# Routed rows are scattered one at a time: each scatter waits until the one in front of it has landed

## The chip, the cores and the metric

The kernel runs on one core of a Trainium2 chip. The metric is the device time of one execution in microseconds (us); the figure given for a kernel is the median of several runs.

The core has five engines with instruction streams of their own: TensorE (PE, matrix products and transposes into PSUM), VectorE (DVE), ScalarE (ACT), GpSimd (POOL) and SyncE (SP, which here only issues DMA transfers). They meet through semaphores: an instruction or a DMA adds to one when it is done, and another engine waits until it has reached a value. A DMA adds 16 when all of it has landed.

## The reference

The input `x` has 4 sequences of 1024 tokens with 128 features. One transformer block is computed, in float32:

```
mod = silu(c) @ wmod                        # six rows per sequence: shifts, scales, gates
h = layernorm(x) * (1 + ca) + sa
x = x + ga * attention(h)                   # 16 heads of 8, rotary positions, causal
h = layernorm(x) * (1 + cb) + sb
w = weights of the 2 best of 7 experts for each token, normalised to a sum of 1
x = x + gb * (shared(h) + sum over e of w[e] * expert_e(h))
```

`shared` and each `expert_e` are the same function with their own weights: `(silu(h @ g.T) * (h @ u.T)) @ d.T` with an inner width of 352.

## The kernel before

The attention takes the first 60% of the time and isn't touched. Behind it the kernel holds 4096 tokens as 32 tiles of 128 rows (`NT`), in two halves of 16 tiles (`GT`), and does the feed-forward part in two ways.

**Shared expert.** TensorE runs `gate_up(n)` and `down(n)` over 8 chunks of 512 tokens, for all tokens in order. Beside this, the router's logits are computed, and DVE works out for each half which two experts each token goes to, and which row of a sorted table it gets (`slot`; lines 1320 to 1397). The table `slot_rows_scratch` lies in DRAM and has 76 tiles of 128 rows (`ST`), 38 for each half (`STG`); every tile holds rows of one expert alone, padded with zero rows.

**Scatter.** POOL copies the tokens into the table with indirect DMAs (`scatter`, line 781): one call takes the 128 rows of a token tile (568 bytes each: 128 features, 7 weights, 7 targets) and writes each row to the table row that `slot` names. There are two calls for each tile, one for the best and one for the second expert, so 32 for each half and 64 in all. Each adds 16 to `s_scatter[half]`.

**Routed experts.** All engines then go through the table's 76 tiles in a software pipeline of slot steps. SP loads a tile into one of four buffers `srow` (line 638), TensorE transposes it (line 1828) and forms gate and up products (line 1840), ScalarE and DVE make the hidden values, TensorE multiplies by the down weights (line 1851), ScalarE scales the result into one of four buffers `y_s` (line 1093), and POOL scatters it to the tokens' places in `routed_results_scratch` with another indirect DMA (line 841). POOL also reads each tile's row weights and targets out of `srow` (lines 829 and 832), two steps ahead of TensorE's products; ScalarE waits for them (`s_meta`) before it writes `y_s`. It also waits until the result scatter four tiles earlier has landed, as the buffer is then free.

**The order around the change.** POOL's stream is written out by hand. It modulates the first half's rows, waits for the table's zero rows (`s_pad_out`) and for `slot`, and issues the first half's 32 scatters. It then waits for the second half's rows and slots, issues the first 8 scatters of the second half, and goes into the slot steps; the other 24 scatters stand one behind each of the first 24 steps (-2 to 21). A result scatter stands in a step from step 3 on.

SP waits for all 32 scatters of the first half (`s_scatter[0]`, line 630) before it loads the first tile of the table, and for all 32 of the second (line 648) before it loads tile 29. Ahead of this SP issues the routed experts' weight loads (lines 617 and 618), which wait for DVE to have split the weights two experts before. Loading runs up to four tiles ahead of TensorE, and needs TensorE's transpose and POOL's reading of the tile that was in the buffer. TensorE enters the slot steps when the shared expert is done.

At the end SP reads the routed results back in token order, and POOL and DVE add them to the stream; the last half's sums (lines 858 to 1540) come after the last tile.

The helper `needs(eng, semaphore, value)` emits a wait only if the value is above zero.

Of the kernel before, what the change touches and what calls it, by code (L numbers as in the profile page):

```python
# [56 lines left out]
TOP = 2  # L57
GRP = 2
GB = B // GRP
GT = NT // GRP  # L60
# [146 lines left out]
def adaln_block(nc, x_d, wq_d, wk_d, wv_d, wo_d, sw_g_d, sw_u_d, sw_d_d, wr_d, rb_d, c_d, wmod_d,  # L207
# [10 lines left out]
    with ctx:  # L218
# [3 lines left out]
        def sem(name):  # L222
            return ctx.enter_context(nc.semaphore(name))
# [227 lines left out]
        s_slot = sem("s_slot")  # L451
        s_expert = sem("s_expert")
        s_pad_out = sem("s_pad_out")
        s_scatter = [sem(f"s_scatter{g}") for g in range(GRP)]
# [70 lines left out]
        def needs(eng, semaphore, value):  # L525

            if not (isinstance(value, int) and value <= 0):
                eng.wait_ge(semaphore, value)
# [149 lines left out]
        def _(pool):  # L678
# [102 lines left out]
            def scatter(k, t):  # L781
                nc.gpsimd.indirect_dma_start(slot_d, bass.IndirectOffsetOnAxis(ap=slot[:, k, t:t + 1], axis=0),  # L782
                                             rows[:, t, :], None).then_inc(s_scatter[t // GT], 16)
# [15 lines left out]

            pool.wait_ge(s_rows, GC)  # L800
            pool.wait_ge(s_pad_out, 16)
            for k in range(TOP):
                pool.wait_ge(s_slot, k + 1)
                for t in range(GT):
                    scatter(k, t)


            pool.wait_ge(s_rows_second, NC - GC)
# [1 line left out]
            def scatter_second(n):  # L810
                k, t = n // GT, GT + n % GT
                if n % GT == 0:
                    pool.wait_ge(s_slot, TOP + k + 1)
                scatter(k, t)

            ahead = 8
            for n in range(ahead):
                scatter_second(n)
# [25 lines left out]
            for s in range(-2, 2 * SU):  # L844
                slot_step(0, s)
                if ahead + s + 2 < TOP * GT:
                    scatter_second(ahead + s + 2)
# [14 lines left out]
        def _(act):  # L862
# [76 lines left out]
            def keep_above(x):  # L939
                _, _, n, h, rows = RING_PIECES[x]  # L940
                room_above(ABOVE[TAKEN[x]])
                ring_written(act, x)
                nc.scalar.activation(above[:, h, rows[0] - CG:rows[-1] - CG + 1, :],
                                     ps[:, ring_bank(x), 0:len(rows) * DW].rearrange("p (q w) -> p q w", w=DW), ACT.Relu).then_inc(s_above, 1)
# [162 lines left out]
        def _(dve):  # L1107
# [111 lines left out]
            def ring_item(x):  # L1219

                _, kind, n, h, what = RING_PIECES[x]
                m, bank = n % 3, ring_bank(x)
                if kind in BY_ACT:
# [320 lines left out]
        def _(pe):  # L1544
# [58 lines left out]

            def ring_write(x):
                _, kind, n, h, what = RING_PIECES[x]
                m, bank = n % 3, ring_bank(x)
                ring_taken(pe, x - RING)
# [317 lines left out]
```

## Time and profile before

| | before |
|---|---|
| median of 3 runs | 798.21 us (798.06 to 799.09) |
| the profiled execution's own time | 799.28 us |
| its span in the profile | 797.6 us |
| PE busy | 689.5 us (86%) |
| DVE busy | 573.5 us (72%) |
| ACT busy | 545.3 us (68%) |
| POOL busy | 341.8 us (43%) |
| scatters of routed rows (line 782) | 64, 64.1 us busy on POOL |
| scatters of results (line 841) | 76, 76.2 us busy on POOL |

How to read it: the profiled execution is one run with the recorder on, and its span runs from its first to its last instruction. Busy time counts instructions that do work; waits, branches and the issuing of plain DMAs are not counted. An indirect DMA of POOL counts as busy while POOL writes its descriptors; the rows move and land after that. The shares are means over the whole span, in which attention, shared expert and routed experts follow on one another, so that what bounds a stage is read from that stage alone. Times in the rows below are from the start of the span.

### The profile page before, as it was taken

How to read it: one execution, taken by the hardware profiler on the slowest of the kernel's cores; microseconds unless marked ns; L12 is line 12 of the kernel's file. 1: busy time of each engine (PE TensorE's matmuls, PEld its weight loads, DVE VectorE, ACT ScalarE, POOL GpSimd, SP SyncE). 2: the span in 40 equal slices, each digit the busy share in tenths (PEclk: the TensorE clock that was granted, in tenths of full speed). 3: DMA queues.
4: the chain of work that ended last, by engine and by line, in shares of the span. 5: the costliest groups of instructions: out<-in, count | busy, mean ns of one | idle time of the engine just before them, and what ended most of it. 6: DMA issues, size and time to landing. Idle time of an engine off the chain costs nothing.

```text
span 797.6 us, 18080 instructions
## 1 busy us (share of the span) xinstructions
PE 689.5 (86%) x5304; PEld 395.0 (50%) x5304; DVE 573.5 (72%) x2042; ACT 545.3 (68%) x1013; POOL 341.8 (43%) x551
## 2 busy tenths in 40 slices
PE   2987899999999999999999987578879989999970
PEld 1543123333333333333333434567668979999960
DVE  5797889999999999999999833575763323333543
ACT  2785269889899888988988688544325646666640
POOL 1367614232322322222322123237547887666652
PEclk9998569999999999999999998589999999999995
DMA  9245021111111111111110089103223322223425
GB/s 259 84 164 210 1 73 47 41 29 27 47 46 48 47 34 31 33 46 46 48 43 8 1 151 197 33 22 92 61 80 80 80 79 80 66 67 102 133 87 158
DMA packets 64760, 59.46 MB, mean 75 GB/s; under 512 B 10798, under 2 KB 52398, under 8 KB 64668
## 3 DMA queue, kind: packets, MB, share of 16 engines
q1 hardware_dynamic: 58924, 46.85, 22.8%
q0 software_dynamic: 4480, 9.64, 3.3%
q10 hardware_dynamic: 1264, 1.84, 0.7%
q8 instruction: 46, 0.75, 0.4%
q14 instruction: 46, 0.38, 0.2%
HBM read 33.57 MB, written 24.33 MB: 73 GB/s over the span
## 4 chain that ended last, share of the span: by engine, by line
PE 58%; DVE 18%; ACT 9%; issue 8%; DMA 3%; POOL 2%; SPq 1%; ACTq 1%; POOLq 0%; DVEq 0%
PE ps L1655 13%; PE ps L1599 10%; PE ps L1840 8%; PE ps L1678 7%; PE ps L1851 5%; DVE junk L1235 5%; ACT probs L970 5%; PE ps L1861 2%; PE ps L1633 2%; PE ps L1747 2%; PE ps L1755 2%; DVE junk L1207 2%; DMA routed_results_scratch<-y_s,s_dest 1%; POOL slot_rows_scratch L782 1%; DVE rot L1190 1%
## 5 line engine op out<-in xcount | busy, mean ns | idle before, releaser
L970 ACT ACTIVATE probs<-ps 128x1024 f32<-128x1024 f32 (+1 forms) x320 | 285.4, 941 | 34.5 <-PE ps L1678 32.1
L1207 DVE CUSTOM_DVE_ANT_0 junk<-ps,tri 128x512 f32<-128x512 f32 (+3 forms) x512 | 218.6, 488 | 13.9 <-PE ps L1599 11.6
L1599 PE MATMUL ps<-ka,qa 61*128 61x256 bf16 (+3 forms) x788 | 186.9, 325 | 9.9 <-DVE rowmax L1207 2.8
L775 POOL TENSOR_SCALAR_AFFINE_SELECT probs<-probs 128x512 f32<-128x512 f32 x128 | 79.7, 634 | 191.9 <-ACT probs L970 191.9
L1655 PE MATMUL ps<-probs,v 128*32 128x512 f32 (+3 forms) x1536 | 157.7, 498 | 1.3 <-POOL probs L775 1.1
L1678 PE MATMUL ps<-qa,ka 64*128 64x512 bf16 (+3 forms) x768 | 144.3, 331 | 7.7 <-ACT probs L970 5.6
L1599 PEld LDWEIGHTS ps<-ka,qa 61*128 61x128 bf16 x788 | 52.9, 95 | 159.9 <-DVE rowmax L1207 80.8
L841 POOL DMA_INDIRECT routed_results_scratch<-y_s,s_dest x76 | 76.2, 1003 | 41.8 <-issue 34.6
L782 POOL DMA_INDIRECT slot_rows_scratch<-rows,slot x64 | 64.1, 1001 | 55.7 <-DVE slot L1390 37.6
L1240 DVE TENSOR_REDUCE leftmax<-ps 128x1 f32<-128x512 f32 x120 | 78.4, 686 | 8.5 <-PE ps L1599 8.5
L1529 DVE TENSOR_TENSOR hid_s<-sg,ps 128x352 f32<-128x352 f32 x76 | 39.6, 521 | 41.2 <-ACT sg L1084 40.7
L1851 PE MATMUL ps<-wd,hidT 128*128 (+1 forms) x456 | 64.5, 277 | 4.6 <-ACT hidT L1102 4.4
L1522 DVE TENSOR_TENSOR h_lo<-ps,h_hi 128x128 fp32r<-128x128 f32 x76 | 22.2, 292 | 63.8 <-ACT h_hi L1077 63.1
L1851 PEld LDWEIGHTS ps<-wd,hidT 128*128 128x128 f32 (+1 forms) x456 | 59.5, 190 | 8.2 <-issue 7.8
L1655 PEld LDWEIGHTS ps<-probs,v 128*32 128x32 f32 x1536 | 33.8, 108 | 54.4 <-issue 49.7
L1678 PEld LDWEIGHTS ps<-qa,ka 64*128 64x128 bf16 x768 | 42.5, 94 | 33.5 <-ACT probs L970 21.1
L1084 ACT ACTIVATE sg<-ps 128x352 f32<-128x352 f32 x76 | 35.2, 464 | 29.4 <-PE ps L1840 28.2
L1093 ACT ACTIVATE y_s<-ps,s_weight 128x128 f32<-128x128 f32 x76 | 27.9, 367 | 38.1 <-PE ps L1851 21.9
L1235 DVE CUSTOM_DVE_ANT_0 junk<-ps,above 128x256 f32<-128x256 f32 x136 | 49.3, 419 | 0.0
L749 POOL TENSOR_TENSOR mrest<-mneg,mparts 32x128 f32<-32x128 f32 x16 | 6.7, 417 | 92.6 <-ACT mparts L933 92.6
L1840 PE MATMUL ps<-w_hi,h_hi 128*128 x152 | 44.6, 375 | 1.6 <-issue 1.6
L1207 DVE DVE_READ_ACCUMULATOR2_ANT rowmax<- 128x1 f32 x512 | 42.9, 84 | 0.1
(195 smaller groups left out, 1170.0 us busy)
## 6 DMA issues: line engine op xcount, KB each, us to landing
slot_rows_scratch<-cst SPq DMA_DIRECT2D x1, 5396.0 KB, 34.9
srow<-slot_rows_scratch SPq DMA_DIRECT2D x76, 71.0 KB
k_parts_scratch<-qk_parts SPq DMA_DIRECT2D x12, 320.0 KB, 2.7
ka<-k_parts_scratch SPq DMA_DIRECT2D x32, 120.0 KB
q_parts_scratch<-qk_parts SPq DMA_DIRECT2D x12, 256.0 KB, 2.6
qa<-q_parts_scratch SPq DMA_DIRECT2D x32, 96.0 KB
ka<-k_parts_scratch SPq DMA_DIRECT2D x32, 80.0 KB
xs<-in_x SPq DMA_DIRECT2D x4, 512.0 KB, 9.9
```

The source lines that it names most:

```text
L775: nc.gpsimd.affine_select(out=p, in_=p, compare_op=ALU.is_ge, fill=0.0, base=0, pattern=[[0, HQ], [1, T]], channel_multiplier=-1).then_inc ...
L782: nc.gpsimd.indirect_dma_start(slot_d, bass.IndirectOffsetOnAxis(ap=slot[:, k, t:t + 1], axis=0), rows[:, t, :], None).then_inc(s_scatter[ ...
L841: nc.gpsimd.indirect_dma_start(y_d, bass.IndirectOffsetOnAxis(ap=s_dest[:, d:d + 1], axis=0), y_s[:, j, :], None).then_inc(s_y_out[j], 16)
L970: nc.scalar.activation(probs[(n * NS + s) % 4][:, 2 * h:2 * h + 2, 0:UNTIL[s] - FROM[s]], ps[:, 2 * h:2 * h + 2, FROM[s]:UNTIL[s]], ACT.Ex ...
L1207: last = V.tensor_tensor_reduce(out=junk[:, bank - 5, at:at + w], in0=ps[:, bank, at:at + w], in1=tri[:, CH - w:CH], scale=1.0, scalar=LOW ...
L1235: last = V.tensor_tensor_reduce(out=junk[:, bank - 5, cols], in0=ps[:, bank, cols], in1=above[:, h, q - CG, :], scale=1.0, scalar=LOW, op0 ...
L1240: last = V.reduce_max(leftmax[m][:, row, q - CG:q - CG + 1], ps[:, bank, :], AX.X)
L1599: last = MM(ps[:, bank, at:at + w], qa[m][g0:g0 + KS, c0 + q * T:c0 + (q + 1) * T], ka[m][g0:g0 + KS, d0 + k0:d0 + k0 + w], start=True, st ...
L1655: last = MM(ps[VW * h:VW * (h + 1), 4, q0:CH], v4[m][:, k, h, :], probs[(n * NS + s) % 4][:, h, p0:p0 + CH - q0], start=begins, stop=ends ...
L1678: last = MM(ps[:, 2 * pair + g, at:at + CH - q0], ka[m][g * HG:(g + 1) * HG, pair * KW + kb * T:pair * KW + (kb + 1) * T], qa[m][g * HG:(g ...
L1840: last = MM(ps[:, 1 + 2 * t2 + g, 0:NI], ht[:, t2, :], wt[:, bass.ds(e, 1), g, :], start=(k == 0), stop=(k == 2))
L1851: last = MM(ps[:, 6, 0:D], hidT[0:w, t2, c, :], wd[0:w, bass.ds(e, 1), c, :], start=(c == 0), stop=(c == len(IC) - 1))
```

## The change

Each scatter is issued only when all scatters in front of it in the same half have landed: before call x of a half POOL waits until `s_scatter[half]` has reached 16 x. Call 0 needs zero and gets no wait. The first half's two loops are written as one. Calls, their order, their data and all other engines' streams are as before.

```diff
             pool.wait_ge(s_rows, GC)
             pool.wait_ge(s_pad_out, 16)
-            for k in range(TOP):
-                pool.wait_ge(s_slot, k + 1)
-                for t in range(GT):
-                    scatter(k, t)
+            for x in range(TOP * GT):
+                k, t = divmod(x, GT)
+                if t == 0:
+                    pool.wait_ge(s_slot, k + 1)
+
+                needs(pool, s_scatter[0], 16 * x)
+                scatter(k, t)
 
 
             pool.wait_ge(s_rows_second, NC - GC)
...
                 k, t = n // GT, GT + n % GT
                 if n % GT == 0:
                     pool.wait_ge(s_slot, TOP + k + 1)
+                needs(pool, s_scatter[1], 16 * n)
                 scatter(k, t)
```

## Rows read from the trace of the kernel before

**Rows 1.** Stretches: length, busy PE, PEld, DVE, ACT, POOL, PE clock, DMA share, GB/s.
```profile
530.00:573.00 43.00, 34.53 (x225) 29.31 (x224) 27.59 (x61) 20.13 (x34) 32.48 (x32) 1.00 0.26 80
...
628.00:661.00 33.00, 30.16 (x201) 25.77 (x200) 10.28 (x25) 16.37 (x61) 27.54 (x49) 1.00 0.29 78
661.00:774.00 113.00, 109.87 (x813) 105.95 (x811) 47.75 (x111) 73.02 (x256) 73.10 (x155) 1.00 0.31 91
```

**Rows 2.** POOL in order of time: start, duration, instruction [idle before, what ended it].
```profile
530.11 1.21 POOL L782 DMA_INDIRECT slot_rows_scratch<-rows,slot  x1 [23.77 <-DVE slot L1390]
531.62 0.96 POOL L782 DMA_INDIRECT slot_rows_scratch<-rows,slot  x1 [0.30 <-issue]
...
570.71 1.33 POOL L782 DMA_INDIRECT slot_rows_scratch<-rows,slot  x1 [0.30 <-issue]
585.83 0.95 POOL L782 DMA_INDIRECT slot_rows_scratch<-rows,slot  x1 [13.79 <-DVE slot L1390]
```

**Rows 3.** The scatter's line by itself: durations in ns, and us from issue to landing.
```profile
L782 POOL DMA_INDIRECT slot_rows_scratch<-rows,slot x64: 952/961/1351, 530.1 to 657.3; - x64
...
DMA to landing us min/median/max: 2.3/2.4/3.6
```

**Rows 4.** SP in order of time (its first row load), and what SP waited for longest.
```profile
589.53 50.08 SPq L638 DMA_DIRECT2D srow<-slot_rows_scratch  x22
...
SPq L617 <- DVE w_lo L1422: 86.1, 5, 42.4
```

**Rows 5.** Chain of waits, 596 to 680 us: start, length, TensorE's gate and up products.
```profile
599.52 1.23 PE ps L1840 x6
...
611.59 1.06 PE ps L1840 x6
...
613.75 0.97 PE ps L1840 x6
```

**Rows 6.** POOL in order of time again, in the slot steps.
```profile
607.45 0.97 POOL L782 DMA_INDIRECT slot_rows_scratch<-rows,slot  x1 [0.30 <-ACT y_s L1093]
...
608.91 1.00 POOL L841 DMA_INDIRECT routed_results_scratch<-y_s,s_dest  x1 [0.16 <-issue]
610.22 0.97 POOL L782 DMA_INDIRECT slot_rows_scratch<-rows,slot  x1 [0.30 <-issue]
...
657.29 0.95 POOL L782 DMA_INDIRECT slot_rows_scratch<-rows,slot  x1 [0.30 <-issue]
```

**Rows 7.** Who waited for whom, 596 to 680 us: us in total, times, longest.
```profile
ACT y_s L1093 <- DMA routed_results_scratch<-y_s,s_dest: 14.3, 11, 2.1
```

**Rows 8.** In order of time: what released a DMA of POOL, and one that followed.
```profile
584.87 0.17 DVE L1390 CAST slot<-slot_f 128x16 int32<-128x16 f32 x1
...
671.81 0.37 ACT L1093 ACTIVATE y_s<-ps,s_weight 128x128 f32<-128x128 f32 x1 [0.31 <-PE ps L1851]
...
672.96 1.00 POOL L841 DMA_INDIRECT routed_results_scratch<-y_s,s_dest  x1 [0.75 <-issue]
```

**Rows 9.** Chain of waits: landings of result scatters, and SP behind the last one.
```profile
653.21 2.87 DMA routed_results_scratch<-y_s,s_dest
...
774.81 2.22 DMA routed_results_scratch<-y_s,s_dest
777.05 0.03 SPq L658
```

**Rows 10.** Chain of waits: two pieces of the shared expert, six matmuls each.
```profile
517.96 2.87 PE ps L1747 x6
...
526.99 1.62 PE ps L1747 x6
```

**Rows 11.** Stretches of 5 us, with columns as in rows 1.
```profile
515.00:520.00 5.00, 2.04 (x5) 1.45 (x6) 4.57 (x16) 0.55 (x2) 0.00 (x0) 0.50 0.00 0
...
525.00:530.00 5.00, 4.04 (x25) 3.13 (x24) 4.45 (x23) 1.19 (x2) 0.00 (x0) 1.00 0.00 0
```

## The prediction

> **What bounds the kernel now.** I read the busy slices and the stretches first, then POOL in order of time, then the chain of waits, then who waits for whom. The stretches [rows 1] show TensorE nearly always busy behind the attention: 34.53 of 43 us while the first half's scatters go out, and 109.87 of 113 us from 661 to 774 us. So a change that only concerns POOL must first use up slack before it costs anything, and the question is where that slack lies.
>
> POOL in order of time [rows 2] shows the first half: 32 scatters from 530.11 to 570.71 us, each beginning 0.30 us behind the end of the one in front, about 1.3 us from start to start. POOL then idles until 585.83 us, when the second half's slots are ready. The scatter's own view [rows 3] has the price of one landing: 2.3 at least, 2.4 in the median, 3.6 us at most, from the issue. Now two or three are in flight at once and nobody waits for a single one. SP, which loads the sorted rows only when all 32 have landed, is not held by them either: its first load goes out at 589.53 us, some 16 us after the last landing (570.71 + 2.4 = 573.1), since it waited for DVE's weight parts before that [rows 4]. TensorE's first routed tile begins at 599.52 us [rows 5]. That is the slack of the first half.
>
> The second half has less. Its first 8 scatters go out ahead of POOL's slot steps, and the other 24 one per step. From 607.45 to 657.29 us a POOL step is scatter, two small operations, result scatter: 18 steps in 49.84 us, 2.77 us each [rows 6]. TensorE's tile takes 2.16 us (611.59 to 613.75) [rows 5]. So in this stretch POOL is the slower one; ScalarE waited 14.3 us, in 11 places, for result scatters to free `y_s` [rows 7]. Only after 657.29 us, with scatters over, does POOL catch up and TensorE set the pace again. The last scatter of the second half is therefore on the path: what delays it delays the end, as the 113 us of TensorE's work behind it [rows 1] have no gap to take the delay in.
>
> **The change.** It adds no operation but 62 waits (31 in each half; the first scatter of each half needs zero and gets none). It takes no wait away. I cost one period, p, from start of a scatter to start of the next:
> - Landing: 2.4 us, the median [rows 3]. Below 2.3 none was seen.
> - Landing to release: 0.02 us, from the last result scatter (774.81 + 2.22 = 777.03) to SP's instruction that waited for it at 777.05 us [rows 9].
> - Release to start: between scatters that wait for nothing the gap is 0.30 us [rows 2], the low bound. A DMA that POOL issues out of a wait starts later: the slots were written at 584.87 + 0.17 = 585.04 and the scatter began at 585.83, 0.79 us [rows 2, 8]; a result was written at 671.81 + 0.37 = 672.18 and its scatter began at 672.96, 0.78 us [rows 8]. The new waits are of this kind: the sequencer stands at the wait and hands nothing to the engine. I take 0.78, which already holds a semaphore's way, so the 0.02 is not added.
>
> p = 2.4 + 0.78 = 3.18 us. Bounds: 2.3 + 0.30 = 2.6 below; above, the slower landing of a result scatter in the crowded stretch, 2.87 [rows 9], with 0.79: 3.66. A stall below 1.3 us would need a landing that beats every one seen, so nothing is gained here.
>
> The Trainium skill ("DMA: Bandwidth & Descriptors", section "Anatomy of one DMA — SWDGE (gpsimd) path") fits a transfer of POOL as 2.0 us fixed plus its bytes over 436 GB/s; for 128 rows of 568 bytes that is 2.17 us, an estimate, against the measured 2.4. With it p would be 2.95 and the time about 14 us less than my sum; the measured landing decides. The same section says that a wait on a semaphore is served by the issuing sequencer before dispatch, which fits the 0.78 us above; no run here yet shows it for a scatter behind a scatter.
>
> First half: scatter 31 starts at 530.11 + 31p = 628.7 us instead of 570.71. All slack is gone: the second half's slots have been ready since 585 us, and the first of its scatters follows 1.26 us later (its 0.96 and the gap of 0.30, [rows 2]) without a wait, at 531.37 + 31p = 629.9. Queued behind it on POOL are 7 more scatters and only then the first slot step, which writes the row weights and targets; ScalarE waits for these with its first result. SP's first load moves to about 631, so TensorE can start some tiles near 636 and then stands, with ScalarE, until POOL's first step near 631 + 7p = 653. That early start is worth nothing: POOL decides.
>
> Second half: its last scatter is 31 periods after the first. In the steps before any result scatter (5 of them) the other work of a step is below p, so the period is p. In the 19 steps with a result scatter, the step's own 2.77 us [rows 6] compete with p. The landing is over at 2.4 us, when the result scatter has just ended (1.46 + 1.00 = 2.46, from 607.45 to 608.91 and its own 1.00 [rows 6, 8]), and then the 0.78 us follow. So p again, not 2.77; if the start-up is hidden beneath the result scatter, 2.77.
>
> Sum: last scatter at 531.37 + 62p = 531.37 + 197.2 = 728.5 us instead of 657.29: 71.2 us later. From there on both kernels do the same: the four `y_s` buffers hold TensorE to the same lead over POOL, and catch-up and tail are the same work. Against the profiled execution's own 799.28 us this is 870.5; that execution is 1.07 us above the median of the runs shown, so 869.4 there. The longest landings, 3.6 us [rows 3], are few, and I add 0.6 us for them. Predicted: 870.
>
> **Rivals.**
> - A, the interleaved steps stay at 2.77 us because the wait is over when POOL comes to it. For: landing (2.4) and end of the result scatter (2.46) nearly coincide. Against: the 0.78 us of start-up come behind the release. Time: 43 periods of 3.18 and 19 of 2.77 make 189.4, less 125.9 (657.29 - 531.37): 63.4 more, 862.
> - B, no start-up: p = 2.6 and 2.77 in the 19 steps. 43 x 2.6 + 52.6 - 125.9 = 38.5 more, 837. Against: every DMA of POOL behind a wait in [rows 8].
> - C, slower landings: 2.87 us under the row loads and results, p = 3.66: 62 x 3.66 - 125.9 = 101 more, 899. For: result scatters and row loads share the queues in the 19 steps. Against: the first half has only weight loads beside it, and 2.4 holds there [rows 3].
> - E, a cold TensorE. It will stand for much of 597 to 653 us, and a piece of six matmuls took 2.87 us at the low clock against 1.62 at the full one [rows 10, 11], 1.77 times. A tile of 2.16 us would be 3.83, above p, and 19 steps would cost 0.65 more each: 12 us, 882. Against: by then TensorE would be the busy one, and in 525 to 530 us it was back at full clock [rows 11]. The Trainium skill's clock page ("TensorE: Matmul & The Clock Gate", section "HAM oscillation — how this bites in real kernels") tells of short bursts between waits for DMAs that each begin cold; the trace agrees so far as 515 to 520 us, with 2.04 us busy of 5, ran at the low clock [rows 11].
> - D, not slower: the first half's 16 us before SP's first load, and POOL's idle 13.8 us behind it, swallow the waits. With the interleaved steps at 2.77, the last scatter comes no later than 657.29 if 531.37 + 43p + 52.6 is no more than that: p at most 1.70 us. It would need landings of 1.4 us with the small gap; a lone result scatter, with nothing else on its queue, still took 2.22 [rows 9]. Then the time stays at 798; a gain would need p below even that and something to use it, which I can't see.
>
> **How the numbers follow.** Forecast 0.60, with its own range 862 to 880; A 0.14; B 0.08; C 0.09; E 0.06; D 0.03. The range 842 to 897 leaves out most of B, the end of C and D, about 0.13. What can be told from no change is about 0.2%, 1.6 us: slower takes all cases but D, 0.97; D goes to the same, 0.02, and faster, 0.01.
>
> **What would show it.** In the changed profile the scatters' median distance in the first half should be near 3.2 us, with idle time before each that ends on a landing of `slot_rows_scratch`; SP's first row load near 631; the first result scatter near 630 + 12p + 1.5 = 670; the last scatter near 728; and 113 us of routed tiles at full clock behind it. A distance near 2.6 is B, 2.77 in the interleaved steps alone is A, ScalarE waiting for TensorE there at a low clock is E. I am wrong in the main if the last scatter is late by 71 us and the end is not: then TensorE had slack behind it that I don't see.

## The result, and the profile after

The changed kernel takes 846.2 us in the median (843.9 to 847.7 over 8 runs), the kernel before 798.1 us beside it: a ratio of 1.060, with a 95% interval from 1.058 to 1.062. It is slower by 48 us, and so within the stated range (842 to 897). But it lies outside the forecast's own 862 to 880, and two thirds of the forecast 72 us came. The profiled execution took 842.66 us, 3.5 us below its median, with a span of 841.0 us; against the profiled execution before (799.28) that is 43.4 us more.

POOL of the changed kernel in order of time, with columns as in [rows 2]:

```profile
527.95 1.21 POOL L782 DMA_INDIRECT slot_rows_scratch<-rows,slot  x1 [23.30 <-DVE slot L1394]
...
549.85 0.96 POOL L782 DMA_INDIRECT slot_rows_scratch<-rows,slot  x1 [1.62 <-DMA slot_rows_scratch<-rows,slot]
552.43 0.96 POOL L782 DMA_INDIRECT slot_rows_scratch<-rows,slot  x1 [1.61 <-DMA slot_rows_scratch<-rows,slot]
...
564.42 0.96 POOL L782 DMA_INDIRECT slot_rows_scratch<-rows,slot  x1 [2.89 <-DMA slot_rows_scratch<-rows,slot]
...
572.66 0.96 POOL L782 DMA_INDIRECT slot_rows_scratch<-rows,slot  x1 [2.10 <-DMA slot_rows_scratch<-rows,slot]
...
611.68 0.96 POOL L782 DMA_INDIRECT slot_rows_scratch<-rows,slot  x1 [1.58 <-DMA slot_rows_scratch<-rows,slot]
612.94 0.96 POOL L782 DMA_INDIRECT slot_rows_scratch<-rows,slot  x1 [0.30 <-issue]
...
645.70 1.00 POOL L782 DMA_INDIRECT slot_rows_scratch<-rows,slot  x1 [2.88 <-DMA slot_rows_scratch<-rows,slot]
...
647.20 1.00 POOL L845 DMA_INDIRECT routed_results_scratch<-y_s,s_dest  x1 [0.16 <-issue]
648.50 0.97 POOL L782 DMA_INDIRECT slot_rows_scratch<-rows,slot  x1 [0.30 <-issue]
...
700.13 0.96 POOL L782 DMA_INDIRECT slot_rows_scratch<-rows,slot  x1 [0.30 <-issue]
```

Four things show. Ahead of each scatter of the first half POOL now stands idle, 1.6 us as a rule, until the one in front has landed, and the undisturbed distance from scatter to scatter is 2.55 to 2.58 us (549.85 to 552.43), not 3.2. A few landings are slow: idle times of 2.9 us (564.42, 645.70). The first scatter of the second half needs no wait and follows 1.26 us behind (611.68, 612.94). In the slot steps the distance is mostly what it was, 2.77 to 2.80 us (645.70 to 648.50), since the landing is over when POOL comes to it.

The scatter's own view has the landing, as in [rows 3], and the view of who waited for whom has the new wait in total (us, times, longest):

```profile
L782 POOL DMA_INDIRECT slot_rows_scratch<-rows,slot x64: 956/960/1462, 527.9 to 700.1; - x64
...
DMA to landing us min/median/max: 2.3/2.3/4.0
```

```profile
POOL slot_rows_scratch L782 <- DMA slot_rows_scratch<-rows,slot: 74.6, 48, 2.9
```

So 48 of the 62 waits held POOL. SP in order of time and the stretches, as in [rows 4] and [rows 1]:

```profile
614.00 23.99 SPq L638 DMA_DIRECT2D srow<-slot_rows_scratch  x7
```

```profile
597.00:629.00 32.00, 7.41 (x34) 6.43 (x34) 2.64 (x7) 2.71 (x9) 12.02 (x14) 0.63 0.14 39
629.00:645.00 16.00, 10.38 (x60) 10.00 (x61) 2.73 (x7) 5.73 (x20) 7.15 (x16) 0.68 0.22 51
...
672.00:705.00 33.00, 28.71 (x183) 23.83 (x182) 8.94 (x22) 15.18 (x58) 27.02 (x50) 1.00 0.29 78
...
715.00:817.00 102.00, 99.52 (x737) 96.12 (x734) 43.95 (x102) 65.88 (x230) 64.03 (x134) 1.00 0.31 92
```

SP's first row load goes out at 614.00 us, when the first half's last scatter has landed (611.68 + 2.3); in the kernel before it went out at 589.53 us, some 16 us behind the last landing. TensorE has 7.41 us of work in the 32 us from 597 to 629 us: the time is lost there and in the 16 us behind, waiting for POOL. From 715 us on it is full, as before.

The account, from scatter to scatter: first half, 31 distances in 611.68 - 527.95 = 83.7 us, 2.70 on average; 1.26; then 12 in 645.70 - 612.94 = 32.8 us, 2.73; then 19 in 700.13 - 645.70 = 54.4 us, 2.86. From the first to the last scatter that is 172.2 us, against 657.29 - 530.11 = 127.2 before: 45.0 more. From the last scatter to the end of the span it is 140.9 us against 140.3. The first scatter started 2.2 us earlier in this execution (527.95 for 530.11); 45.0 + 0.6 - 2.2 is the 43.4 us between the two profiles. Where the 45.0 us arise: the first half's distances take 43.1 us more (they took 40.6), of which 13.9 go into the idle time that POOL had ahead of the second half's slots; the next 12 take 15.9 more (they took 16.9); the last 19 take the same in all (54.6 before, 2.07 of them a wait for the first result).

### The profile page after: what moved, and what is told of

It reads as the page before. It is cut to its first block and busy times, and to the rows that moved or that the text cites. A ratio compares the mean times of both kernels' runs of the same rounds, so it can differ in the third digit from the quotient of the medians.

```text
span 841.0 us, 18082 instructions
## 1 busy us (share of the span) xinstructions
PE 695.9 (83%) x5304; PEld 398.9 (47%) x5304; DVE 573.7 (68%) x2042; ACT 545.3 (65%) x1013; POOL 341.5 (41%) x551
## 5 line engine op out<-in xcount | busy, mean ns | idle before, releaser
L1211 DVE CUSTOM_DVE_ANT_0 junk<-ps,tri 128x512 f32<-128x512 f32 (+3 forms) x512 | 218.6, 488 | 13.9 <-PE ps L1603 11.6
L1855 PE MATMUL ps<-wd,hidT 128*128 (+1 forms) x456 | 66.9, 284 | 10.5 <-ACT hidT L1106 10.3
L1855 PEld LDWEIGHTS ps<-wd,hidT 128*128 128x128 f32 (+1 forms) x456 | 61.3, 196 | 15.4 <-issue 15.3
L1659 PEld LDWEIGHTS ps<-probs,v 128*32 128x32 f32 x1536 | 33.8, 108 | 54.4 <-issue 49.7
L1832 PE MATMUL ps<-eye,srow 128*128 128x128 f32 x76 | 21.8, 287 | 32.4 <-DMA srow<-slot_rows_scratch 31.7
L1844 PE MATMUL ps<-w_hi,h_hi 128*128 x152 | 46.4, 387 | 1.7 <-issue 1.7
```

The costliest lines, as they stand in the source:

```text
L1211: last = V.tensor_tensor_reduce(out=junk[:, bank - 5, at:at + w], in0=ps[:, bank, at:at + w], in1=tri[:, CH - w:CH], scale=1.0, scalar=LOW ...
L1659: last = MM(ps[VW * h:VW * (h + 1), 4, q0:CH], v4[m][:, k, h, :], probs[(n * NS + s) % 4][:, h, p0:p0 + CH - q0], start=begins, stop=ends ...
L1844: last = MM(ps[:, 1 + 2 * t2 + g, 0:NI], ht[:, t2, :], wt[:, bass.ds(e, 1), g, :], start=(k == 0), stop=(k == 2))
L1855: last = MM(ps[:, 6, 0:D], hidT[0:w, t2, c, :], wd[0:w, bass.ds(e, 1), c, :], start=(c == 0), stop=(c == len(IC) - 1))
```

## The experiments

**Which half costs what.** Two kernels, each with the waits of one half alone.

```diff
# first half only: in scatter_second
-                needs(pool, s_scatter[1], 16 * n)
# second half only: in the first half's loop
-                needs(pool, s_scatter[0], 16 * x)
```

> Only the first half's 31 waits are left in; the second half's scatters go out as in the kernel before. Theory 1 (the end hangs on POOL's last scatter): 31 periods of 2.70 us instead of 1.31 make the first half end 43 us later, of which the 14 us that POOL stood idle for the second half's slots are slack, so the second half starts 29 us later, and about 2 us of that are taken up by POOL's idle time before its first result scatter: 27 us more than before, about 825. Rival (TensorE's first tile decides, which SP's weight loads hold until 589 us anyway): the first half's end moves from 573 to 616 us, 17 us past the first tile: at most 817.

> Only the second half's 31 waits are left in. Theory 1: the 12 periods up to the first result scatter are 2.7 instead of 1.4 us, 16 us more, less the 2 us idle; the 19 interleaved steps are 2.77 to 2.87 us as they were, at most 2 us more: 14 to 16 us, about 813. With the first half's 27 us it should add up to some 43 to 45 us. Rival (the 24 waits among the slot steps are what costs, 0.4 us each, and the 8 ahead of them are hidden): 10 us, about 808, with longer interleaved steps.

Measured: the first half alone 827.1 us, ratio 1.035 (1.034 to 1.037), 28.4 us more than before; the second alone 816.4 us, ratio 1.022 (1.020 to 1.024), 17.7 us more. Together 46.1, against 48.1 for both. So the costs add, and the first half costs 28 and not the 19 us of the rival. POOL of the first kernel in order of time, and below it POOL's first result scatter in the kernel before:

```profile
614.21 0.96 POOL L782 DMA_INDIRECT slot_rows_scratch<-rows,slot  x1 [1.58 <-DMA slot_rows_scratch<-rows,slot]
615.48 0.96 POOL L782 DMA_INDIRECT slot_rows_scratch<-rows,slot  x1 [0.30 <-issue]
...
633.29 1.00 POOL L844 DMA_INDIRECT routed_results_scratch<-y_s,s_dest  x1 [0.16 <-issue]
634.60 0.97 POOL L782 DMA_INDIRECT slot_rows_scratch<-rows,slot  x1 [0.30 <-issue]
...
684.46 0.96 POOL L782 DMA_INDIRECT slot_rows_scratch<-rows,slot  x1 [0.30 <-ACT y_s L1096]
```

```profile
606.14 1.00 POOL L841 DMA_INDIRECT routed_results_scratch<-y_s,s_dest  x1 [2.07 <-issue]
```

The second half starts at 615.48 instead of 585.83 us, 29.7 later, and its 18 steps from 634.60 to 684.46 take 2.77 us each, exactly as before. SP's first row load moves in this kernel too, to 616.53 us, 27.0 later, so the time alone would not tell POOL from TensorE's first tile. But POOL no longer waits for the first result (0.16 us idle at 633.29, where it was 2.07 at 606.14), so no tile holds it up; and in the second kernel SP's first row load stays at 589.23 us, and the time still grows by 17.7 us.

The first kernel also bears on the cold clock (rival E). In this kernel TensorE idled at the low clock until 615 us and ran its first tiles at it, as the stretches show:

```profile
600.00:615.00 15.00, 0.00 (x0) 0.00 (x0) 0.00 (x0) 0.00 (x0) 5.57 (x6) 0.50 0.09 29
615.00:625.00 10.00, 4.77 (x15) 4.14 (x16) 1.30 (x4) 1.19 (x4) 7.56 (x9) 0.50 0.32 88
625.00:630.00 5.00, 5.00 (x32) 4.78 (x31) 1.63 (x4) 2.91 (x10) 4.48 (x12) 0.83 0.32 83
630.00:635.00 5.00, 5.00 (x40) 4.92 (x40) 2.15 (x5) 3.30 (x13) 4.20 (x9) 1.00 0.41 105
```

Yet POOL's steps were not held up by it; once busy, TensorE was at the full clock from 630 us on. In the changed kernel the low clock reaches into the steps with result scatters, and two of their distances (from 648.50 to 651.28 and on to 654.05) are 2.78 and 2.77 us all the same:

```profile
650.00:655.00 5.00, 4.43 (x18) 4.42 (x19) 1.10 (x3) 2.16 (x10) 4.23 (x6) 0.50 0.31 84
```

```profile
651.28 0.97 POOL L782 DMA_INDIRECT slot_rows_scratch<-rows,slot  x1 [0.30 <-issue]
654.05 0.96 POOL L782 DMA_INDIRECT slot_rows_scratch<-rows,slot  x1 [0.30 <-issue]
```

The second kernel missed the expected 14 to 16 us by 2. Its POOL shows 12 distances in 32.25 us (585.70 to 617.95), 2.69 each, and 19 in 56.0 us (617.95 to 673.95), 2.95 each, where at most 2.87 was expected:

```profile
617.95 1.00 POOL L782 DMA_INDIRECT slot_rows_scratch<-rows,slot  x1 [1.29 <-DMA slot_rows_scratch<-rows,slot]
...
667.08 0.97 POOL L782 DMA_INDIRECT slot_rows_scratch<-rows,slot  x1 [0.30 <-issue]
671.17 0.97 POOL L782 DMA_INDIRECT slot_rows_scratch<-rows,slot  x1 [1.63 <-DMA slot_rows_scratch<-rows,slot]
673.95 0.96 POOL L782 DMA_INDIRECT slot_rows_scratch<-rows,slot  x1 [0.30 <-issue]
```

Most steps stay at 0.30 us idle; single slow landings, as that at 671.17, make the excess.

**Is it the landing or the wait?** Two semaphores for each half, taken in turn, so that two scatters may be in flight. Each scatter adds to the semaphore of its turn, and SP waits for both.

```diff
-        s_scatter = [sem(f"s_scatter{g}") for g in range(GRP)]
+        s_scatter = [sem(f"s_scatter{g}") for g in range(2 * GRP)]
...
-                needs(pool, s_scatter[0], 16 * x)
+                needs(pool, s_scatter[x % 2], 16 * (x // 2))
...
-                needs(pool, s_scatter[1], 16 * n)
+                needs(pool, s_scatter[2 + n % 2], 16 * (n // 2))
```

> Each scatter waits for the landing of the one before the last (two semaphores for each half, taken in turn), so two are in flight; 60 waits are left. Theory 1 (the landing is the price): the period is the larger of 1.27 and (2.3 + 0.25) / 2 = 1.28 us, so 1.3, and the time that of the kernel before, 798 to 801. Rival (a wait in POOL's stream costs by itself, as the instruction behind it can't be prepared ahead): 0.3 to 0.5 us for each that isn't hidden, 43 of them less the slack: 803 to 812.

Measured: 799.8 us, ratio 1.0015 (1.0005 to 1.0024), about 1 us more than before. 60 waits are in it and cost next to nothing. POOL in order of time:

```profile
533.03 0.95 POOL L784 DMA_INDIRECT slot_rows_scratch<-rows,slot  x1 [0.33 <-DMA slot_rows_scratch<-rows,slot]
534.29 0.96 POOL L784 DMA_INDIRECT slot_rows_scratch<-rows,slot  x1 [0.30 <-DMA slot_rows_scratch<-rows,slot]
...
541.63 0.96 POOL L784 DMA_INDIRECT slot_rows_scratch<-rows,slot  x1 [1.20 <-DMA slot_rows_scratch<-rows,slot]
```

The waits are there (a landing stands as releaser), but the idle time is mostly the 0.30 us of a scatter that waits for nothing, as was expected; a slow landing still shows through (541.63). Such landings are not free: the first half's 31 distances take 46.1 us instead of 40.6, and the next 12 take 19.4 instead of 16.9. Nearly all of this went into idle time that POOL had anyway, ahead of the second half's slots and of the first result. The price of the change is the landing that nothing covers, not the wait.

**Where the missing 0.5 us of each period went.** The prediction priced release to start at 0.78 us; the changed kernel shows about 0.25 (2.55 to 2.58, less the landing of 2.3). The profile of the changed kernel counts 18082 instructions, that of before 18080: 62 waits came and two instructions. So I took it that a wait rides on the DMA instruction behind it, and that in [rows 8] something stood between. In the kernel before, POOL increments a semaphore between the wait for a result and its scatter. Three kernels test this. The first (e3) puts such an increment between wait and scatter, the second (e6) the same increments ahead of the wait:

```diff
# wait apart
                 needs(pool, s_scatter[0], 16 * x)
+                if x:
+                    pool.sem_inc(s_seen_pool, 1)
# increment ahead
+                if x:
+                    pool.sem_inc(s_seen_pool, 1)
                 needs(pool, s_scatter[0], 16 * x)
```

(The second half is edited alike; the second kernel has one more increment, behind the wait for the second half's rows.)

> As the changed kernel, but between each wait and its scatter POOL increments a semaphore that nobody waits for. Theory 1 (the wait rides on the DMA instruction itself, which is already with the engine when the landing comes, so that only 0.25 us follow the landing): with another instruction between, the start-up of 0.65 to 0.78 us seen for result scatters is paid behind each landing; 43 periods grow by 0.4 to 0.5 us to about 3.1, the 19 interleaved steps by 0.2 to 0.3: 22 to 27 us more than the changed kernel, 868 to 873, the forecast of the prediction. Theory 2 (the release by a landing is quick, whereas that by DVE or ScalarE is slow): no change, 846, period 2.56.

> As e3_wait_apart, with the same 62 increments, but each stands ahead of the wait, so that the wait is directly in front of its scatter again. Theory 1 (what stands between wait and scatter costs): back to the changed kernel's 2.56 us from scatter to scatter, 845 to 846; the two places where a scatter has a slot wait too (number 16 of each half, 0.4 to 0.5 us longer in the changed kernel) are as short as the others, since the increment takes the slot wait. Rival (the 62 increments cost by themselves, wherever they stand): 870 to 874 as in e3.

Measured: wait apart 874.0 us, ratio 1.093 (1.090 to 1.097), 27.8 more than the changed kernel, a little above the 22 to 27 expected; increments ahead 846.4 us, ratio 1.059 (1.057 to 1.060), the changed kernel's time. The same 62 increments cost 28 us behind the wait and nothing in front of it. POOL of both in order of time, wait apart first:

```profile
533.28 0.96 POOL L782 DMA_INDIRECT slot_rows_scratch<-rows,slot  x1 [2.15 <-DMA slot_rows_scratch<-rows,slot]
536.36 0.96 POOL L782 DMA_INDIRECT slot_rows_scratch<-rows,slot  x1 [2.12 <-DMA slot_rows_scratch<-rows,slot]
...
673.34 0.97 POOL L782 DMA_INDIRECT slot_rows_scratch<-rows,slot  x1 [0.64 <-issue]
676.44 0.97 POOL L782 DMA_INDIRECT slot_rows_scratch<-rows,slot  x1 [0.64 <-issue]
```

```profile
532.60 0.96 POOL L782 DMA_INDIRECT slot_rows_scratch<-rows,slot  x1 [1.59 <-DMA slot_rows_scratch<-rows,slot]
535.16 0.96 POOL L782 DMA_INDIRECT slot_rows_scratch<-rows,slot  x1 [1.60 <-DMA slot_rows_scratch<-rows,slot]
...
573.29 0.96 POOL L782 DMA_INDIRECT slot_rows_scratch<-rows,slot  x1 [1.61 <-DMA slot_rows_scratch<-rows,slot]
...
654.39 0.97 POOL L782 DMA_INDIRECT slot_rows_scratch<-rows,slot  x1 [0.30 <-issue]
657.16 0.96 POOL L782 DMA_INDIRECT slot_rows_scratch<-rows,slot  x1 [0.30 <-issue]
```

With the wait apart the distance is 3.08 us, which is the landing of 2.3 and the prediction's 0.78; with the increments ahead it is 2.56. In the slot steps it is 3.10 apart (673.34 to 676.44) and 2.77 ahead (654.39 to 657.16). POOL's own work sets the pace there, and the landing is over when POOL comes to the wait, so no idle time can hide an increment. As the distance stays at 2.77, the increment itself costs nothing that shows; its place is what counts. Scatter 16 of the first half, which waits for its slots too, had 2.10 us idle in the changed kernel (572.66 there) and has 1.61 once an increment takes the slot wait (573.29 here). So a second wait on the same DMA costs the same half microsecond as an instruction between.

The third kernel (e4) asks whether the releaser matters. It is the kernel before, with the increment moved ahead of the wait for a result (in the steps that are written out), and with the second half's slot wait alone in front of its first scatter:

```diff
             pool.wait_ge(s_rows_second, NC - GC)
+            pool.sem_inc(s_seen_pool, 1)
...
-                    pool.wait_ge(s_y, t + 1)
-                    pool.sem_inc(s_seen_pool, 1)
+                    if isinstance(t, int):
+                        pool.sem_inc(s_seen_pool, 1)
+                        pool.wait_ge(s_y, t + 1)
+                    else:
+                        pool.wait_ge(s_y, t + 1)
+                        pool.sem_inc(s_seen_pool, 1)
```

> The kernel before, all scatters free, with two edits: in the slot steps that are written out, the increment between the wait for a result and its scatter stands ahead of that wait; and the second half's slot wait alone stands directly in front of its first scatter. Theory 1 (a wait right in front of the DMA rides on it, whoever releases it): result scatters start 0.25 to 0.3 us after ScalarE's end instead of 0.77, the first scatter of the second half 0.3 instead of 0.79 us after DVE's; the last result scatter is on the path, so 0.5 us less in all, 797.6, not to be told from before. Theory 2 (a release by a landing is quick, one by an engine slow): 0.77 and 0.79 stay.

Measured: 797.5 us, ratio 0.9985 (0.9976 to 0.9995). DVE, POOL and ScalarE in order of time:

```profile
584.33 0.17 DVE L1395 CAST slot<-slot_f 128x16 int32<-128x16 f32 x1
...
584.78 0.98 POOL L782 DMA_INDIRECT slot_rows_scratch<-rows,slot  x1 [13.28 <-DVE slot L1395]
...
773.43 0.37 ACT L1098 ACTIVATE y_s<-ps,s_weight 128x128 f32<-128x128 f32 x1 [1.21 <-PE ps L1856]
...
774.07 0.96 POOL L846 DMA_INDIRECT routed_results_scratch<-y_s,s_dest  x1 [1.05 <-ACT y_s L1098]
```

From the slots' end (584.50) to the scatter 0.28 us instead of 0.79; from the result's end (773.80) to its scatter 0.27 instead of 0.77 (774.04 to 774.81 in the kernel before). So within these 0.03 us it doesn't matter who releases, only what stands between wait and DMA.

**Does the last scatter decide in the kernel before too?** 12 instead of 8 of the second half's scatters ahead of the slot steps (e7).

```diff
-            ahead = 8
+            ahead = 12
```

> The kernel before with 12 instead of 8 of the second half's scatters ahead of the slot steps. Theory 1 (from 586 us to its last scatter POOL's own work decides, except for 2.07 us in which it waits for the first result): the 4 scatters fill that idle time, the last result scatter beside a scatter comes 2 us earlier, 796.5. Rival (the later row weights of the first tile, 5 us, hold ScalarE's first result, and the tiles behind it): the same or up to 3 us more, 798 to 801.

Measured: 799.9 us, ratio 1.0013 (1.0004 to 1.0022): the expectation of a gain missed, and the time is in the rival's range. POOL in order of time:

```profile
608.57 1.00 POOL L841 DMA_INDIRECT routed_results_scratch<-y_s,s_dest  x1 [0.16 <-issue]
...
648.66 0.96 POOL L782 DMA_INDIRECT slot_rows_scratch<-rows,slot  x1 [0.30 <-issue]
```

The last scatter did come 8.6 us earlier than in [rows 6] (648.66 for 657.29), but then with 4 tiles more still to do, at 2.16 us each [rows 5]. The first result scatter comes 2.4 us later (608.57 for 606.14), and 4 slow steps saved give 4 x 0.61 = 2.4 us back. What I had left out: the last scatter fixes the end only if the same number of tiles stands behind it, as in the changed kernel. A last kernel has 9 scatters ahead and the edit of e4:

> e4_result_wait_on_dma with 9 instead of 8 scatters ahead of the slot steps. Theory 1, mended by e7 (a scatter moved ahead fills POOL's idle 2.07 us and shortens the slower interleaved stretch by one step, in which POOL needs 2.77 and TensorE 2.16 us, but what is moved beyond that idle time delays the first result scatter): the ninth fits into the idle time whole, one step gains 0.6 us, so 0.5 us less than e4, about 797. Rival (TensorE's entry into the slot steps decides, and the lead is lost anyway): as e4, 797.5 to 798.

Measured: 797.6 us, ratio 0.9981 (0.9972 to 0.9990), not to be told from e4's 797.5. Both lie 0.15 to 0.2% below the kernel before, and whether the ninth scatter has a part in that stays open.

## Why the prediction was right, and where it was wrong

**The path: right.** The slack of the first half was used up, the delay of POOL's last scatter was the delay of the end (45.0 and 45.6 us, both counted from the first scatter), and what follows took 140.9 us for 140.3. The first half alone and the second alone add up to the whole within 2 us.

**Release to start, 0.78 us: wrong, and the main miss.** It measured 0.25 us, behind a landing. I took the price from DMAs that had another instruction or a second wait between release and start [rows 8], and the new waits stand directly in front of their DMA. The sum's term was 43 periods of 3.18 us; they measured 2.70 and 2.73 on average, that is 31 x 0.48 + 12 x 0.45 = 20.3 us too much. The start alone makes 43 x 0.53 = 22.8 of that, and the landings take some of it back. With the increment between, the kernel took 874 us, near the 870 that the prediction's own sum gave. The Trainium skill describes the changed kernel's case ("Perfetto Trace Analysis", section "DMA Instruction — SWDGE (GPSIMD)"): the instruction is pushed to a wait queue and its semaphores are waited for there, while the sequencer can go on to the next one. The 0.27 us behind ScalarE, the 0.25 behind a landing and the two instructions that came with 62 waits fit this; the queue itself stands in no row here, so that this is why the start is short is argued and not shown. The prediction had read another sentence of the Trainium skill as support for 0.78 ("DMA: Bandwidth & Descriptors", section "Anatomy of one DMA — SWDGE (gpsimd) path"), that the wait happens on the issuing sequencer before dispatch; the measured 0.25 decides against that reading.

**Landing, 2.4 us: a little high, with a tail that was a little low.** The median was 2.3. Late landings, up to 4.0 us, bring the mean distance from 2.56 to 2.70, with a small part from issues that took POOL longer (1.46 us at most for the usual 0.96) and from scatter 16's second wait. I had added 0.6 us for slow landings in all, and the excess is 31 x 0.14 = 4.3 us in the first half alone. The fit of the Trainium skill that the prediction quotes ("DMA: Bandwidth & Descriptors", section "Anatomy of one DMA — SWDGE (gpsimd) path") gave 2.17 us as an estimate; it lies 0.13 us below the 2.3, which is also the shortest landing seen.

**The interleaved steps: wrong, and rival A's mechanism right.** The prediction let the 0.78 us follow when the result scatter has ended. The landing and the short start behind it are over when POOL arrives, and 2.77 us stay; slow landings, and scatter 16 with its two waits, make 2.86 of it on average. My 3.18 was 19 x 0.32 = 6.0 us too much. Together the misses are 26 us, which is the 71 us forecast for the profile less the 45.0 found.

**Rivals.** B (no start-up) had a chance of 0.08, and its two periods, 2.6 us and 2.77 in the interleaved steps, are those of the undisturbed scatters: the mechanism found is B's and not the forecast's. Its 837 us came 9 below the median, since it had no slow landings, and lies below the stated range. So that the median lies in the range owes something to luck: the slow distances are worth some 6 us in the profiled execution (31 x 0.14 + 12 x 0.17), and its 842.66 us would have come to about 836 without them, an estimate. C fell, as slow landings came singly; D fell, as idle time swallowed only 13.9 of the first half's 43.1 us. E's low clock was there (0.50 in the first kernel's 615 to 625 us, 0.63 from 597 to 629 and 0.50 from 650 to 655 in the changed one) and cost nothing that shows, as POOL's steps ran at 2.77 us beside it.

## What to carry to other kernels

A wait for a transfer costs the landing that nothing covers. Two transfers in flight covered the usual landing here, and idle time of POOL took up most of the late landings: before a wait is priced, count what is in flight, not the waits. Put the wait that comes last directly in front of the DMA that it holds, and let earlier waits and other semaphore instructions stand ahead of it; between wait and DMA, such an instruction cost POOL half a microsecond behind a landing, and 0.33 us in the slot steps. And when a delay is read off the last piece of a stage, ask how many tiles are left behind that piece: the end moves with it one for one only if the number stays.

## What the hardware showed that I had not expected

- A DMA of POOL started 0.25 to 0.28 us after its release, by a landing, DVE or ScalarE alike, when one wait stood directly in front of it; 0.77 to 0.79 us with another instruction or a second wait between.
- Single landings of a 71 KB scatter took 4.0 us where the median was 2.3, with one transfer in flight as with two (4.4 us at most there). What makes them slow was not tried. In each of the four kernels that scatter the first half one at a time, its longest distance begins within 1.1 us of a pair of SP's weight loads (in the changed kernel 3.85 us from 560.57, with loads at 559.57 and 559.94). Not every pair has a long distance beside it, and no run takes the loads away, so this is a coincidence in time and no shown cause.
